# A second tile list ordered by batch level, its tables built with tiles on partitions, and two result batches loaded beside the last turn

### What does this kernel compute?

```python
# x (8, 1024, 128), adj (8, 1024, 1024); 8 experts, hidden size 512, 2 choices per token
def gnn(x, adj, W_t, b_t, W_h, theta):
    norm = jnp.power(jnp.sum(adj, axis=-1) + 1e-06, -0.5)[..., None]
    f_hom = jnp.einsum('bnd,de->bne', x, theta) * norm
    f_hom = jnp.einsum('bnm,bmd->bnd', adj, f_hom) * norm
    f_het = jnp.einsum('bnd,de->bne', x, W_h)
    gate = jax.nn.sigmoid(jnp.einsum('bnd,de->bne', x, W_t) + b_t)
    return jax.nn.elu(gate * f_hom + (1.0 - gate) * f_het)

def ffn(x, Wg, bg, W1, b1, W2, b2):
    topk_scores, topk_idx = jax.lax.top_k(jnp.einsum('bsd,ed->bse', x, Wg) + bg, 2)
    topk_probs = jax.nn.softmax(topk_scores, axis=-1)
    combine = jnp.sum(topk_probs[..., None] * jax.nn.one_hot(topk_idx, 8), axis=-2)
    out = jnp.zeros_like(x)
    for e in range(8):
        h = jax.nn.relu(jnp.einsum('bsd,hd->bsh', x, W1[e]) + b1[e])
        out = out + combine[..., e:e + 1] * (jnp.einsum('bsh,dh->bsd', h, W2[e]) + b2[e])
    return out

x = x + gnn(layernorm(x), adj, ...)
x = x + ffn(layernorm(x), ...)
```

### Which lines change?

The second list gets four levels (batches 0 to 4, then 5, 6 and 7) of eight experts, in place of two. Both tables are worked out with one tile on each partition: VectorE leaves three columns in `entry`, TensorE transposes them into one row of PSUM, and VectorE copies that row to `tab`. The first table's copy stands in the last batch's step, and the second list's work is 12 parts and a copy in place of 14 parts. SyncE reads back batch 5 once 13 turns have returned and batch 6 once 15 have, both after the loads of the last turn are issued; batch 7 alone still waits for all 17. Batch 6 has a place of its own in `y_in`.

```diff
-    SEG = 2 * NE
-    TURN1 = -(-(K * N * B0 // P + NE - 1) // R)
+    LEVELS = B - B0 + 1
+    SEG = LEVELS * NE
+    TURN1, TURN2, TURN3 = (-(-(K * N * b // P + NE - 1) // R) for b in range(B0, B))
+    REST_PARTS = 12
...
@@ SyncE, after the last turn's loads
-            for s in range(R):
-                sp.wait_ge(returned[s], 16 * TURNS)
-            for b in range(B0, B - 1):
-                load_y(b, b % 2)
+            turns_returned(TURN2)
+            load_y(B - 3, 1)
+            turns_returned(TURN3)
+            for k in range(K):
+                sp.dma_start(y_in[:, 2, k, :], expert_out_kb[k, B - 2, :, :]).then_inc(y_late_loaded, 16)
+            turns_returned(TURNS)
             for h in range(2):
                 half = slice(h * TD // 2, (h + 1) * TD // 2)
                 for k in range(K):
-                    sp.dma_start(y_in[:, 2, k, half], expert_out_kb[k, B - 1, :, half]).then_inc(y_last_loaded[h], 16)
+                    sp.dma_start(y_in[:, 3, k, half], expert_out_kb[k, B - 1, :, half]).then_inc(y_last_loaded[h], 16)
...
@@ TensorE
+            def turn_entries(n, tiles):
+                pe.wait_ge(entries_ready, n)
+                for j in range(3):
+                    m = pe.transpose(entry_ps[:, j * tiles:(j + 1) * tiles], entry[0:tiles, j:j + 1],
+                                     ident[0:tiles, 0:tiles])
+                m.then_inc(entries_turned, 1)
+
             def last_step(b, par, tile_step):
-                aggregate(b, par, 0, range(0, 7))
+                aggregate(b, par, 0, range(0, 1))
+                pe.wait_ge(proj_read, T * B)
+                turn_entries(1, FULL)
+                aggregate(b, par, 0, range(1, 7))
...
@@ beside the tiles, TensorE
+                if tau == 23 + REST_PARTS:
+                    turn_entries(2, REST)
...
@@ VectorE, tables
-            def reached(lo, hi, n, ends, last=link):
-                at = reach[:, lo * n:hi * n].rearrange("p (t e) -> p t e", e=n)
-                iota = tile_iota[:, lo:hi].rearrange("p (t o) -> p t o", o=1).broadcast_to((P, hi - lo, n))
-                last(dve.tensor_tensor(at, iota, ends.rearrange("p (o e) -> p o e", o=1).broadcast_to((P, hi - lo, n)),
-                                       ALU.is_ge))
...
+            def segments(n, part, last):
+                if part == 0:
+                    link(dve.tensor_scalar(reach[:, 0:n], (whole_end if n == NE else tiles_end)[:, 0:n], tile_at[:, 0:1],
+                                           None, ALU.is_le))
+                    link(dve.tensor_reduce(segment[:, :], reach[:, 0:n], AX_X, ALU.add))
+                    last(dve.tensor_tensor(reach[:, 0:n], reach[:, 0:n], row_step[:, 0:n], ALU.mult))
+                if part == 1:
+                    dve.tensor_copy(segment_i[:, :], segment[:, :])
+                    link(dve.tensor_reduce(row_steps[:, :], reach[:, 0:n], AX_X, ALU.add))
+                    dve.tensor_scalar(expert_i[:, :], segment_i[:, :], NE - 1, None, ALU.bitwise_and)
+                    last(dve.scalar_tensor_tensor(first_row[:, :], tile_at[:, :], float(P), row_of[:, 0:1], ALU.mult,
+                                                  ALU.add))
+                if part == 2:
+                    dve.tensor_scalar(entry[:, 0:1], expert_i[:, :], float(H), None, ALU.mult)
+                    dve.tensor_scalar(entry[:, 1:2], expert_i[:, :], float(P), None, ALU.mult)
+                    dve.tensor_tensor(entry[:, 2:3], first_row[:, :], row_steps[:, :], ALU.add).then_inc(entries_ready, 1)
+
+            def table(n, at, tiles):
+                dve.wait_ge(entries_turned, n)
+                dve.tensor_copy(tab[0:1, :, at:at + tiles],
+                                entry_ps[:, 0:3 * tiles].rearrange("p (j t) -> p j t", j=3)).then_inc(tables_ready, 1)
...
@@ VectorE, last_step
                 combine(b - 1, 1 - par, 1)
+                table(1, 0, FULL)
                 gate_bias(b, par)
...
@@ VectorE, step of batch 6
-                first_table(range(2, 5))
+                first_table(range(2, 3))
                 if nxt2:
                     x_stats(b + 2, par, r + 1)
                 degree_rows(b + 1)
-                first_table(range(5, 7))
+                first_table(range(3, 4))
                 inverse_roots(b, par, range(DEG, VAR_X1 + 1))
                 scale_f_hom(b + 1, 1 - par, 0)
                 combine(b, par, 0)
                 top_two(b - 1, 1 - par)
                 residual(b, par, 0)
-                first_table(range(7, 8))
+                first_table(range(4, 6))
...
@@ VectorE, after the last tile
-            for b in range(B0, B - 1):
-                add_choices(b, b % 2, b // 2, 0, 1)
-                add_residual(b, b % 2, 0, 1)
+            add_choices(B - 3, 1, B // 2 - 2, 0, 1)
+            add_residual(B - 3, 1, 0, 1)
+            fresh()
+            dve.wait_ge(y_late_loaded, 16 * K)
+            dve.wait_ge(x1_kept[0], 16 * B // 2)
+            link(dve.tensor_tensor(y_in[:, 2, 0, :], y_in[:, 2, 0, :], y_in[:, 2, 1, :], ALU.add))
+            add_residual(B - 2, 2, 0, 1)
...
```

More of the change, by code:

```diff
@@ L59, in build @@
     REST = TILES - FULL
-    SEG = 2 * NE
-    TURN1 = -(-(K * N * B0 // P + NE - 1) // R)
+    LEVELS = B - B0 + 1
+    SEG = LEVELS * NE
+    assert FULL <= P and REST <= P, "a table's tiles lie on partitions"
+    TURN1, TURN2, TURN3 = (-(-(K * N * b // P + NE - 1) // R) for b in range(B0, B))
     C_TURN = TURNS - B0
     BESIDE = 5
+    REST_PARTS = 12
     ROW = D + 2
@@ L145, in build @@
         b2_sb = sb("b2_sb", [P, NE * D])
-        y_in = in_adj(1, 3 * K * TD).rearrange("p (s k n) -> p s k n", s=3, k=K)
+        y_in = in_adj(1, 4 * K * TD).rearrange("p (s k n) -> p s k n", s=4, k=K)
         rt = in_adj(0, R * ROW).rearrange("p (s r) -> p s r", r=ROW)
@@ L154, in build @@
         pad_at = sb("pad_at", [P, NE], I32)
-        tile_iota = sb("tile_iota", [P, FULL])
-        upto = sb("upto", [P, SEG, SEG])
+        tile_at = sb("tile_at", [P, 1])
+        upto = sb("upto", [P, NE, NE])
         region = sb("region", [P, SEG])
@@ L161, in build @@
         taken = sb("taken", [P, NE])
+        upto_tile = sb("upto_tile", [P, SEG])
         n_tiles = sb("n_tiles", [P, SEG])
         from_tile = sb("from_tile", [P, SEG])
-        tiles_upto = sb("tiles_upto", [P, SEG, SEG])
+        tiles_upto = sb("tiles_upto", [P, LEVELS, NE, NE])
         tiles_end = sb("tiles_end", [P, SEG])
@@ L167, in build @@
         row_step = sb("row_step", [P, SEG])
[L168 to L174, removed]
+        reach = sb("reach", [P, SEG])
+        segment = sb("segment", [P, 1])
+        segment_i = sb("segment_i", [P, 1], I32)
+        expert_i = sb("expert_i", [P, 1], I32)
+        row_steps = sb("row_steps", [P, 1])
+        first_row = sb("first_row", [P, 1])
+        entry = sb("entry", [P, 3])
+        tab = sb("tab", [P, 3, TILES], I32)
+        tab_w2, tab_e, tab_row = tab[:, 0, :], tab[:, 1, :], tab[:, 2, :]
         bank = [ps(f"bank{i}", [P, 512]) for i in range(8)]
@@ L188, in build @@
         last_gate_ps = last_ps[:, 0:T * NE]
+        entry_ps = last_ps[0:1, 288:288 + 3 * FULL]
         last_rank_ps, last_total_ps = last_ps[:, 128:128 + T * NE], last_ps[:, 256:256 + NE]
@@ L225, in build @@
         pad_at_ready, tables_ready = sem("pad_at_ready"), sem("tables_ready")
+        entries_ready, entries_turned = sem("entries_ready"), sem("entries_turned")
         rt_loaded = [sem(f"rt_loaded{i}") for i in range(R)]
@@ L233, in build @@
         y_loaded = [sem(f"y_loaded{i}") for i in range(2)]
+        y_late_loaded = sem("y_late_loaded")
         y_last_loaded = [sem(f"y_last_loaded{h}") for h in range(2)]
@@ L402, in _, with turns_returned @@
                 load_turn(i)
-            for s in range(R):
-                sp.wait_ge(returned[s], 16 * TURN1)
+            def turns_returned(n):
+                for s in range(R):
+                    sp.wait_ge(returned[s], 16 * n)
+            turns_returned(TURN1)
             for b in range(2):
@@ L441, in _ @@
                       allow_small_or_imprecise_dtypes=True)
-            pool.iota(tile_iota[:, :], pattern=[[1, FULL]], base=0, channel_multiplier=0,
+            pool.iota(tile_at[:, :], pattern=[[0, 1]], base=0, channel_multiplier=1,
                       allow_small_or_imprecise_dtypes=True)
-            pool.iota(region[:, :], pattern=[[0, 2], [REG, NE]], base=0, channel_multiplier=0,
+            pool.iota(region[:, :], pattern=[[0, LEVELS], [REG, NE]], base=0, channel_multiplier=0,
                       allow_small_or_imprecise_dtypes=True)
@@ L448, in _ @@
             pool.wait_ge(pool_chain, 4)
-            for e in range(SEG):
+            for e in range(NE):
                 pool.memset(upto[:, e, 0:e + 1], 1.0)
@@ L1232, in place_rows @@
                 dve.tensor_copy(slot[:, par, :, :], slot_f[:, :, :]).then_inc(slots_ready, 1)
[L1234 to L1245, removed]
@@ L1247, in rows_of_segments @@
```

(89 more changed lines are left out.)

### What does the profiler show before the change?

How to read it: one execution, slowest core, us unless ns; L and a number is a source line. 1 busy time by engine, 2 the same in 40 slices (tenths; PEclk the granted TensorE clock), 3 DMA queues, 4 the chain that set the end, 5 groups by cost and what they waited for, 6 DMA issues and landing times.

```text
span 517.9 us, 15388 instructions
## 1 busy us (share of the span) xinstructions
PE 482.9 (93%) x4328; PEld 443.4 (86%) x4329; DVE 354.4 (68%) x1567; ACT 264.4 (51%) x801; POOL 267.1 (52%) x300
## 2 busy tenths in 40 slices
PE   3997999999999999989999999999999999999940
PEld 1694788888888888989999999999999999999930
DVE  3666878878787888987676775545555557777735
ACT  1305364646465555556576555555555555555520
POOL 3000005747474747477667777777555545554430
PEclk9999999999999999999999999999999999999985
DMA  7986259997969592575878788787777698999548
GB/s 247 411 344 278 97 193 354 316 397 246 326 217 327 192 333 93 148 252 151 244 199 250 232 230 231 224 255 221 216 207 215 207 306 269 330 325 309 169 165 308
DMA packets 74544, 129.91 MB, mean 251 GB/s; under 512 B 10496, under 2 KB 42496, under 8 KB 70784
## 3 DMA queue, kind: packets, MB, share of 16 engines
q1 hardware_dynamic: 62672, 106.63, 64.7%
q0 software_dynamic: 8448, 17.45, 9.4%
q10 hardware_dynamic: 3376, 5.24, 2.8%
HBM read 98.21 MB, written 22.69 MB: 233 GB/s over the span
## 4 chain that ended last, share of the span: by engine, by line
PE 80%; DVE 9%; DMA 4%; issue 3%; SPq 2%; ACT 1%; DVEq 0%; POOL 0%; POOLq 0%
PE bank L751 23%; PE bank L765 22%; PE bank L593 14%; PE bank L580 6%; PE bank L560 4%; PE bank L741 3%; PE bank L629 3%; PE bank L534 2%; DMA adj_sb<-in_adj_t 2%; DMA adj_sb<-expert_out 1%; PE bank L526 1%; DVE stats L1028 1%; PE bank L608 1%; SPq L358 1%; DVE z_sb L1142 1%
## 5 line engine op out<-in xcount | busy, mean ns | idle before, releaser
L477 POOL DMA_INDIRECT routed<-payload,slot x128 | 131.2, 1025 | 141.1 <-DVE slot L1232 98.8
L499 POOL DMA_INDIRECT expert_out<-adj_sb x136 | 131.7, 969 | 91.1 <-ACT adj_sb L938 63.9
L751 PE MATMUL bank<-w_sb,adj_sb 128*128 x1088 | 144.8, 276 | 0.0
L765 PE MATMUL bank<-adj_sb 128*128 128x128 f32 x1088 | 143.7, 275 | 0.0
L751 PEld LDWEIGHTS bank<-w_sb,adj_sb 128*128 128x128 f32 x1088 | 132.2, 192 | 1.4 <-issue 0.6
L765 PEld LDWEIGHTS bank<-adj_sb 128*128 128x128 f32 x1088 | 132.4, 192 | 0.0
L593 PEld LDWEIGHTS bank<-proj_sb,adj_sb 128*128 128x128 f32 x896 | 109.9, 193 | 15.9 <-DVE proj_sb L1119 2.9
L1466 DVE TENSOR_SCALAR adj_sb<-bank,adj_sb 128x128 f32<-128x128 f32 x272 | 82.9, 347 | 54.1 <-PE bank L765 52.7
L593 PE MATMUL bank<-proj_sb,adj_sb 128*128 128x128 f32 x896 | 112.5, 278 | 2.2 <-DVE proj_sb L1119 2.2
L938 ACT ACTIVATE adj_sb<-adj_sb 128x128 f32<-128x128 f32 x136 | 54.6, 402 | 111.2 <-DVE adj_sb L1455 111.2
L944 ACT ACTIVATE adj_sb<-bank,adj_sb 128x128 f32<-128x128 f32 x272 | 82.4, 353 | 0.4 <-PE bank L765 0.4
(11 more groups left out here) (137 smaller groups left out, 421.5 us busy)
## 6 DMA issues: line engine op xcount, KB each, us to landing
adj_sb<-in_w1b_t SPq DMA_DIRECT2D x136, 258.0 KB
adj_sb<-in_adj_t SPq DMA_DIRECT2D x32, 1024.0 KB, 8.6
adj_sb<-routed SPq DMA_DIRECT2D x136, 65.0 KB
adj_sb<-expert_out SPq DMA_DIRECT2D x14, 512.0 KB
x<-in_x SPq DMA_DIRECT2D x8, 512.0 KB, 7.0
x_t_sb<-in_x_t SPq DMA_DIRECT2D x8, 512.0 KB, 5.7
x<-z_sb SPq DMA_DIRECT2D x8, 512.0 KB, 4.8
out<-x ACTq DMA_DIRECT2D x7, 512.0 KB, 4.3
```

Of the source, the lines that this page charges most:

```text
L477: pool.indirect_dma_start(routed[:, :], bass.IndirectOffsetOnAxis(ap=slot[:, par, k, t:t + 1], axis=0), payload[:, par, k, t, :], None).th ...
L499: pool.indirect_dma_start(expert_out[:, :], bass.IndirectOffsetOnAxis(ap=dest[:, s:s + 1], axis=0), y_out[:, s, :], None).then_inc(returne ...
L751: m = pe.matmul(bank[6 + (c + 1) % 2][:, 0:D], h_t[:, (c + 1) % 2, j * P:(j + 1) * P], w2_sb[:, cols(col + j * D, D)], start=(j == 0), sto ...
L765: m = pe.matmul(bank[2 * (c % 2) + half][:, j * P:(j + 1) * P], w1[:, (c + 1) % R, n * P:(n + 1) * P], rt_t[:, (c + 1) % 2, :], start=True ...
```

### What were the times without the change?

| | |
|---|---|
| median of 3 runs | 519.93 us (518.93 to 522.05) |
| profiled execution, its own time | 519.71 us |
| its span in the profile | 517.9 us |
| mean granted TensorE clock | 0.981 of full speed |
| PE busy | 482.9 us (93%) |
| DVE busy | 354.4 us (68%) |
| ACT busy | 264.4 us (51%) |
| POOL busy | 267.1 us (52%) |

### What was expected?

The tail was taken as bound by transfers, then VectorE, and the middle by VectorE's chain. From 519.9 us, 7 at the end and 1 in the middle came off, giving 511.9; 512.0 us was expected, between 509.0 and 515.3.

### Did it help?

The edit saved 0.92% of the run time.

| | before | after |
|---|---|---|
| median | 519.90 us (518.93 to 522.05) | 515.63 us (515.25 to 515.98) |
| ratio, 95% interval | | 0.9908 [0.9882, 0.9935] |
| profiled execution, its own time | 519.71 us | 515.25 us |
| its span | 517.9 us | 513.5 us |

The change takes 4.3 us off by the medians, 0.8%, and 0.9% by the ratio. 512.0 us was forecast, between 509.0 and 515.3; the median lies 0.3 us above that range, and the ratio times 519.9 us, 515.1 us, just inside it.

A forecast was written before the change was run, and what follows sets the result against it.

The forecast's parts named there:

- The tail is bound by 3 MB of reads and the additions behind them, and 2 MB of them can go a turn earlier: Behind the last tile: 1 MB of reads stays, batches 5 and 6 are added by about 501.4; 7 us off the path.
- 1 MB of reads takes about 5 us with its latency, the halves at 3.3 and 5 us: In the tail: batch 7's halves there at about 505 and 506.7 us, last addition ending at about 508.3, not 515.4.
- a likely give-back of 1 to 2 us: At the end: additions and stores of batches 5 and 6 coincide with last scatters and reads; called likelier than 521 us.
- The long additions could hold up the last scatters: Before the tail: batches 5 and 6's additions coincide with the last scatters, part of a give-back of 1 to 2 us.
- The middle is VectorE's chain, and a table with 2 us less work wins 1 us: From 195.6 to 230 us: narrower table operations save 2 us; TensorE's idle 2.0 us and six transposes limit it to 1 us.
- The second table's shorter parts are worth nothing beside tiles that TensorE bounds: Beside the tiles, whose number stays 136: the second table's shorter parts gain nothing.
- The moved reads hold up the last turn, and the kernel takes 521 us: Last turn: 2 MB delay weights or scatters 7 us, VectorE waits 2 us longer for transposes; about 521 us, no chance of its own.

### Why the prediction had the right cause and too large a gain

The main cause of the outcome is that the reads of two result batches moved out from behind the last tile: the time from the first read there to the end fell from 16.2 to 11.9 us, and with these reads alone put back the kernel took as long as before (0.9994 of it, [0.9969, 1.0018]). The forecast was a gain of 8 us, 7 at the end and 1 in the middle; 4.3 us came, nearly all of it at the end. The largest part of what is missing is batch 6's output store, issued among the last reads: with it left out the time from the first of them to the end was 9.5 us and not 11.9. The forecast gave 0.83 to faster by over 1% and 0.15 to within 1%, and the ratio of 0.9908 is the second. That the time comes so near the stated range is owed to the width of the range and not to the sum, two of whose terms were too large.

- **The tail is bound by 3 MB of reads and the additions behind them, and 2 MB of them can go a turn earlier.** Right. Both batches were in place when the last tile was through, and their four additions ran from 497.96 to 502.84 us, inside the wait for the last scatter and for batch 7. They began and ended about 1.5 us later than forecast (496.3 and 501.4). The start was misread: VectorE's last small additions beside the tiles ended at 498.20 in the kernel before, not at 496.3. This cost nothing by itself but set when batch 6's store was issued.
- **1 MB of reads takes about 5 us with its latency, the halves at 3.3 and 5 us.** This is the step that failed, with 5.5 and 8.0 us measured. About that size holds for reads that no store joins: the kernel before had the first of its 3 MB there after 4.9 us, and with batch 6's store left out the changed kernel had it after 5.6 us. The estimate left that store out of the sum, and named it with the others only as a likely give-back of 1 to 2 us. The change itself puts it there: its additions end at 502.8 us, the store is issued at 503.03, and batch 7's reads are issued from 501.56 to 503.5. With that store left out the end takes 9.5 us and not 11.9, and the kernel is at 0.9855 of the time before, against 0.9908: 2.4 to 2.8 us, though the two intervals, [0.9813, 0.9897] and [0.9882, 0.9935], still touch. Leaving out batch 5's store won nothing (12.2 us), and reading older rows in their place changed nothing (8.0 us). What is then left is small: for this end of the kernel 9.1 us were forecast (501.7 to 510.8). The 3 MB from which the 5 us were worked out had taken 11.3 us or more, not 11: their last packets begin after 513.0 us.
- That transfers issued by different engines "will ultimately run on the same 16 DMA engines and interleave with each other" is a rule of the Trainium skill (DMA: Bandwidth & Descriptors, "Issuing engines are not separate DMA queues"). The trace agrees for the second half, where store and reads shared 343 GB/s. For the first half it shows more than interleaving: the reads were down to 100 GB/s while no packet of the store had begun.
- **The long additions could hold up the last scatters.** They did not: the last scatter took 2.62 us and landed 0.1 us earlier than before.
- **The middle is VectorE's chain, and a table with 2 us less work wins 1 us.** Wrong: this term came to nothing. VectorE did get 1.9 us shorter from 190 to 200 us, and then waited for TensorE's transposes of the degrees until 198.97; it went on at 199.00, where it had come out of the old table at 199.20. The 0.2 us were gone again at the first tiles: the transposes that waited there began at 232.14, before at 232.07. TensorE's wait before them fell from 2.0 to 1.8 us only because it came to them later.
- **The second table's shorter parts are worth nothing beside tiles that TensorE bounds.** Right as far as it can be measured: with the reads put back the kernel took 0.9994 of the time before, with the new list and tables in place. VectorE was busy for 27.3 us in place of 30.6 from 270 to 312 us, and TensorE for 41.94 in place of 42.0.
- **The moved reads hold up the last turn, and the kernel takes 521 us.** This did not come. These reads were issued from 485.0 to 486.9 us, and from 485 to 495 us TensorE was busy for all of the 10 us in both kernels, while the DMA engines' busy share rose from 0.39 to 0.94.

### What carries over to other kernels?

When reads are moved away from the end of a kernel, ask what their earlier completion sets free: here the result's store, half a megabyte, which nobody waited for, was issued 1.5 us behind the first of the reads that set the end and took back about a third of what the change might have won. A store that may come late is best kept from being issued among the requests for the last reads; whether holding it back is better in all was not tried. Before counting a shorter step on one engine, look in the chain for what the next step needs from another engine: here the step that was shortened could start only 0.2 us earlier, and not even that reached the first tiles.

### What was not expected of the hardware?

- A store that is issued among the requests for reads slows them before it moves data itself: 100 to 138 GB/s with batch 6's store issued and none or one of its packets begun, 243 and 306 GB/s without it. The store's landing took 6.1 us in the changed kernel, where each of the two stores of that size ahead of it took 2.9 us.
- A store that is issued when the requests are long out does not: in the kernel before, batch 5's store was issued 3 us behind the last request, and the reads ran at 328 GB/s in the 2 us behind it. That store too landed late, after 5.7 us. Whether it is the time between the requests and the store or how much was already moving that makes the difference was not tried.
- Issuing takes time that decides the order: four reads kept SyncE's queue for 1.98 us, two for 0.81 us, and what another queue issues in that time comes among them. With two requests all 1 MB landed after 6.0 us, with four after 8.0 us, in both cases with the stores in place; the size of the rows changed along with it, and the two were not told apart.
